# Attention kernel: scores of a step start at a fifth of the next step and run over into the step after it

## The edit

The spread of the scores keeps its length of one whole step and begins at 0.2, so that the last eight of the 38 units (30 to 37, the `TAIL`) are done by PE in the first fifth of the following step, between the maxima 0 to 7 of a newer group, with `values` 3 to 6; `values` 7 follows the second score unit of the next group. The turning of the newer maxima stays ahead of maxima unit 3, behind four of the tail units. ACT does exponentials 30 to 33, then its two placing copies, then exponentials 34 to 37, the new group's exponentials 0 to 29, with the copy of the context behind number 3. The maxima unit that waits for ACT's placing is unit 5, before it was unit 4 (of the two, unit 5 is the one that writes the turned bank again). The turnings of the context and the projection are four units later.

```diff
-        MAX_AT, CTX_AT, TOK_AT, PROJECT_AT = 3, 11, 16, 22
+        MAX_AT, CTX_AT, TOK_AT, PROJECT_AT = 3, 15, 20, 26
...
-        SCORES_FROM = 0.14
+        SCORES_FROM = 0.2
...
-                out.append(first + (1.0 - first) * (at + cost / 2) / total)
+                out.append(first + (at + cost / 2) / total)
...
+        MAXIMA, HEAD, TAIL = range(3)
+        scores_at = spread([n * (hi - lo) + 180 for _, _, n, lo, hi in score_units], SCORES_FROM)
+        FIRST_TAIL = min(w for w, x in enumerate(scores_at) if x >= 1.0)
...
+        mixed += [(x, HEAD, w) if w < FIRST_TAIL else (x - 1.0, TAIL, w) for w, x in enumerate(scores_at)]
         order = [(kind, n) for _, kind, n in sorted(mixed)]
+        PLACE_BEFORE = [n for kind, n in order[order.index((MAXIMA, MAX_AT)):] if kind == TAIL][0]
+        LAST_VALUES_AT, COPY_AT = 1, 3
...
-                if n == MAX_AT + 1 and parts_of(alike(b, hg))[1]:
+                if n == MAX_AT + 2 and parts_of(alike(b, hg))[1]:
                     wait(pe, placed_act, 2 * GROUPS * b + 2 * hg)
...
-                    if kind == 0:
-                        if n == MAX_AT:
-                            if has_ctx:
-                                values(GROUPS * b + (hg - 2), (hg - 2) % GROUPS, KC - 1)
-                            if has_scores:
-                                turn_maxima(b, hg)
+                    if kind == MAXIMA:
+                        if n == MAX_AT and has_scores:
+                            turn_maxima(b, hg)
...
-                    elif has_scores:
-                        scores(n2, before, n)
+                    elif kind == TAIL and has_ctx:
+                        scores(n3, older, n)
                         kc = score_units[n][0]
-                        if kc >= 1 and n == last_of[kc]:
-                            values(n2, before, kc - 1)
+                        if n == last_of[kc]:
+                            values(n3, older, kc - 1)
+                    elif kind == HEAD:
+                        if has_scores:
+                            scores(n2, before, n)
+                            kc = score_units[n][0]
+                            if kc >= 1 and n == last_of[kc]:
+                                values(n2, before, kc - 1)
+                        if n == LAST_VALUES_AT and has_ctx:
+                            values(n3, older, KC - 1)
...
-                if has_ctx:
-                    copy_context(GROUPS * b + (hg - 2))
-                if has_scores:
-                    place_maxima(b, hg)
-                    exps(GROUPS * b + (hg - 1))
+                for w in range(FIRST_TAIL, NS):
+                    if w == PLACE_BEFORE and has_scores:
+                        place_maxima(b, hg)
+                    if has_ctx:
+                        exps(GROUPS * b + (hg - 2), w)
+                for w in range(FIRST_TAIL):
+                    if has_scores:
+                        exps(GROUPS * b + (hg - 1), w)
+                    if w == COPY_AT and has_ctx:
+                        copy_context(GROUPS * b + (hg - 2))
```

More of the change, by code:

```diff
@@ L438, in spread @@
             for cost in costs:
-                out.append(first + (1.0 - first) * (at + cost / 2) / total)
+                out.append(first + (at + cost / 2) / total)
                 at += cost
             return out
-        mixed = [(x, 0, n) for n, x in enumerate(spread([n * (k1 - k0) + 150 for _, n, _, k0, k1 in max_units], 0.0))]
-        mixed += [(x, 1, w) for w, x in enumerate(spread([n * (hi - lo) + 180 for _, _, n, lo, hi in score_units], SCORES_FROM))]
+        MAXIMA, HEAD, TAIL = range(3)
+        scores_at = spread([n * (hi - lo) + 180 for _, _, n, lo, hi in score_units], SCORES_FROM)
+        FIRST_TAIL = min(w for w, x in enumerate(scores_at) if x >= 1.0)
+        mixed = [(x, MAXIMA, n) for n, x in enumerate(spread([n * (k1 - k0) + 150 for _, n, _, k0, k1 in max_units], 0.0))]
+        mixed += [(x, HEAD, w) if w < FIRST_TAIL else (x - 1.0, TAIL, w) for w, x in enumerate(scores_at)]
         order = [(kind, n) for _, kind, n in sorted(mixed)]
+        PLACE_BEFORE = [n for kind, n in order[order.index((MAXIMA, MAX_AT)):] if kind == TAIL][0]
+        LAST_VALUES_AT, COPY_AT = 1, 3
         block = ctx.enter_context(nc.Block())
@@ L552, in step @@
                 n2, before = GROUPS * b + (hg - 1), (hg - 1) % GROUPS
+                n3, older = GROUPS * b + (hg - 2), (hg - 2) % GROUPS
                 if has_max:
@@ L580, in _, with exps @@
         def _(act):
[L581 to L587, removed]
+            def exps(n2, w):
+                kc, h0, heads, lo, hi = score_units[w]
+                wait(act, wide_full, n2 * NS + (w + 1))
+                if lo == 0 and h0 == 0:
+                    wait(act, pv_done, n2 * KC + (kc - 1))
+                src = wide_bank[w % 3][:, 0:heads * (hi - lo)].rearrange("p (h q) -> p h q", h=heads)
+                nc.scalar.activation(probs[kc % 2][:, h0:h0 + heads, lo:hi], src, ACT.Exp).then_inc(exp_done, 1)
             def place_maxima(b, hg):
```

## The computation

```python
q, k, v = jnp.split(jnp.einsum('bsd,de->bse', x, W_qkv), 3, axis=-1)
q = _layernorm(q, q_scale); k = _layernorm(k, k_scale)
...
scores = jnp.einsum('bshd,bthd->bhst', q / jnp.sqrt(Hd), k)      # B=4, S=1024, H=16, Hd=8
scores = jnp.where(future, jnp.finfo(scores.dtype).min, scores)
attn = jax.nn.softmax(scores, axis=-1)
ctx = jnp.einsum('bhst,bthd->bshd', attn, v)
out = jnp.einsum('bsd,de->bse', ctx.reshape(B, S, D), W_out)
```

## The kernel as it stood

| | before |
|---|---|
| median of 3 (lowest to highest), us | 3942.09 (3939.62 to 3942.71) |
| span of the profiled execution, us | 3935.9 |
| PE busy over the span | 3711.3 us (94%) |
| attention steps in the span | about 140 to 700 us |
| PE / DVE / ACT / POOL busy in 220 to 260 us | 37.46 / 31.10 / 26.92 / 6.44 of 40 us |
| mean granted clock in 220 to 260 us | 0.96 |
| maxima reduce on DVE (L653), 608 of them | mean 655 ns |
| exponential on ACT (L587), 608 of them | mean 581 ns |
| diagonal mask on POOL (L622), 128 of them | mean 640 ns |
| start of ACT's placing copies in successive steps, us | 204.01, 238.02, 272.04, 309.01, 342.99 |

### Its profile

One profiled execution on the slowest core, in us unless ns is written; L12 is line 12 of the kernel. 1 busy time (PEld: TensorE's weight loads), 2 busy tenths in 40 slices (PEclk: granted clock), 3 DMA queues, 4 the chain that ended last, 5 costly groups with the idle time before them and its releaser, 6 DMA issues. The chain is left out here.

```text
span 3935.9 us, 173961 instructions
## 1 busy us (share of the span) xinstructions
PE 3711.3 (94%) x65792; PEld 2529.8 (64%) x65792; DVE 3223.8 (82%) x6438; ACT 2892.6 (73%) x5873; POOL 3062.5 (78%) x3927
## 2 busy tenths in 40 slices
PE   4898998699999999999999999999999999999997
PEld 2344443377777777777777777777777777777775
DVE  7777776488888888888888888888888888888885
ACT  4466666477777777777777777777777777777774
POOL 4211111699999999999999999999999999999993
PEclk8798989899999999999999999999999999999998
DMA  2422220322222322223222223222232222222222
GB/s 77 74 37 38 30 34 1 90 67 64 64 64 64 92 64 64 64 64 92 64 64 64 64 73 83 64 64 64 64 92 64 64 64 64 75 64 64 64 65 55
DMA packets 176134, 250.64 MB, mean 64 GB/s; under 512 B 46726, under 2 KB 65796, under 8 KB 175108
## 3 DMA queue, kind: packets, MB, share of 16 engines
q1 hardware_dynamic: 176004, 248.94, 25.8%
HBM read 39.08 MB, written 8.39 MB: 12 GB/s over the span
## 5 line engine op out<-in xcount | busy, mean ns | idle before, releaser
L1059 PE MATMUL w_ring<-w_wqkv,w_xs 128*128 (+1 forms) x2304 | 1154.9, 604 | 22.9 <-DMA w_scales<-in_L_ffn_k_scale 19.3
L1450 POOL TENSOR_TENSOR w_qr<-w_raw,w_tc 128x512 f32<-128x512 f32 x384 | 489.3, 1274 | 164.7 <-PE w_ring L1079 159.1
L1464 POOL TENSOR_TENSOR w_qr<-w_qr,w_qrot 128x512 f32<-128x512 f32 x384 | 572.3, 1490 | 0.0
L1059 PEld LDWEIGHTS w_ring<-w_wqkv,w_xs 128*128 128x128 f32 x2304 | 378.5, 191 | 188.7 <-issue 162.1
L1457 POOL TENSOR_TENSOR w_qrot<-w_raw,w_tc 128x512 f32<-128x512 f32 x384 | 485.9, 1276 | 0.0
L653 DVE TENSOR_REDUCE a_row_max<-a_ring 128x1 f32<-128x512 f32 (+3 forms) x608 | 366.6, 655 | 123.6 <-PE a_ring L480 65.8
L622 POOL TENSOR_SCALAR_AFFINE_SELECT a_probs<-a_probs 128x512 f32<-128x512 f32 x128 | 81.9, 640 | 461.2 <-ACT a_probs L587 461.2
L1135 PEld LDWEIGHTS w_ring<-w_pts,w_vw 64*64 64x64 f32 x24576 | 378.3, 135 | 95.0 <-issue 95.0
L587 ACT ACTIVATE a_probs<-a_wide 128x512 f32<-128x512 f32 (+1 forms) x608 | 310.4, 581 | 159.7 <-PE a_wide L501 157.4
L1250 ACT ACTIVATE w_ksq<-w_ring 128x512 f32<-128x512 f32 x384 | 229.3, 597 | 266.6 <-PE w_ring L1059 266.6
L1135 PE MATMUL w_ring<-w_pts,w_vw 64*64 64x32 f32 x24576 | 400.0, 220 | 5.8 <-issue 4.2
(11 more groups left out here) (158 smaller groups left out, 8662.3 us busy)
## 6 DMA issues: line engine op xcount, KB each, us to landing
w_vw<-w_v SPq DMA_DIRECT2D x1152, 128.0 KB, 2.3
w_vw<-w_v SPq DMA_DIRECT2D x768, 64.0 KB, 2.0
a_q_stack<-q_parts SPq DMA_DIRECT2D x144, 64.0 KB
a_k_stack<-k_parts SPq DMA_DIRECT2D x144, 64.0 KB
w_wqkv<-in_L_ffn_Wqkv SPq DMA_DIRECT2D x6, 1536.0 KB, 6.1
q_parts<-ap_parts SPq DMA_DIRECT2D x8, 384.0 KB, 3.4
k_parts<-ap_parts SPq DMA_DIRECT2D x8, 384.0 KB, 3.5
w_wo<-in_L_ffn_Wo SPq DMA_DIRECT2D x12, 256.0 KB, 3.4
```

What stands on the lines that cost most here:

```text
L1059: nc.tensor.matmul(bank(what, i, u)[:], xs[u][:], rhs, start=True, stop=True).then_inc(done, 1)
L1450: nc.gpsimd.tensor_tensor(by_head(qr[i][:]), by_head(raw[i][:]), wide(table(u, Q_COS)), ALU.mult).then_inc(q_straight[i], 1)
L1464: nc.gpsimd.tensor_tensor(qr[i][:], qr[i][:], qrot[i][:], ALU.add).then_inc(q_added[i], 1)
```

## Forecast, written ahead of the run

PE was taken as the limit in the attention steps, except at each step's start. Waits 29, clock 18 and last step 3, minus 6 for the mask, make 44 us less: 3899 us expected, between 3881 and 3925.

## On the chip

Run time went down by 1.0%.

The kernel after takes 3900.91 us (median of 4 runs, 3897.36 to 3903.42) against 3940.99 us before (median of 4 runs, 3939.62 to 3942.71): a ratio of 0.9899 with a 95% interval of 0.9887 to 0.9911, so 35 to 45 us faster. The profiled span is 3898.5 us against 3935.9 us.

A forecast was written before the change was run, and what follows sets the result against it.

The forecast's parts named there:

- PE is the limit, and its stops at the step's start are on the path: Attention steps: PE busy nearly always except at each step's start, stopping for DVE, then ACT's 2.03 us placing copies.
- The clock falls because of the stop: After the stop PE's granted clock falls to 0.50, back within 4 us; 1.5 us a step, 18 us over 12 boundaries.
- 29 us of waits for ACT and DVE go, 6 us come back for a mask: Over 13 steps, 23.5 us placing and 5.4 us DVE waits go; mask wait behind placing adds 0.4 us a step.
- The long stops where the hardware loop turns round stay: At the turns of the hardware loop, PE's long stops were expected to remain; no size given.
- 3 us in the last score step: In the last score step, tail scores fill PE's 2.36 us placing stop, about 3 us with the splitting ahead.
- The way to the other side: Placing amid exponentials delays wide banks and masks; PE stops 2 to 3 us every step; about 3955 us; slower: 0.04.

## Afterwards

### Why the prediction was right, and where its terms were off

The forecast was 3899 us (3881 to 3925), faster with a chance of 0.90; measured were 3900.91 us. Its terms add up to 44 us less, which from 3942.09 us is 3898 us. The main cause of the 40 us is that PE no longer stops at the start of each attention step while ACT makes its two placing copies of 2.03 us, and that with the stop the fall of TensorE's clock behind it goes too. The number that shows it: with everything of the change kept and only that stop put back, the kernel took 3940.51 us, 39.6 us more than the kernel after and as long as before (ratio 0.9997, 0.9987 to 1.0006).

The figures below are from twelve successive steps in each trace. Two of them hold a turn of the hardware loop; an ordinary step is one with 241 matmul records and no turn.

- **PE is the limit, and its stops at the step's start are on the path.** Right. The change removes no work, yet an ordinary step went from 34.0 to 31.5 us, with PE idle for 1.2 us of it instead of 2.5 us.
- **The clock falls because of the stop, 1.5 us in each of 12 steps, 18 us in all.** The cause was right. Two runs show it: 1.6 us of useless matmuls put into the old stop brought the clock from 0.95 to 1.00 in ordinary steps and made the kernel before 14 to 25 us faster (3921.16 us); the stop put back into the kernel after brought the falls back. The sum came near (PE was busy for 16.4 us less over the twelve steps), but not by equal shares. A fall cost 1.2 us in an ordinary step, and two of the twelve steps had none. 8.9 of the 16.4 us lie in the two steps with the turn and the two behind them, where PE also stopped for 4.5 to 5.4 us at the turn in the kernel before; which of the two stops that part belongs to was not tested. After the stop the granted clock was 0.50, which is 1.2 GHz. The Trainium skill, "TensorE: Matmul & The Clock Gate", section "Wait — 56ns, not 53.3ns?", gives 426.7 ns from start to start of 512-column matmuls at the lower level and 215.7 ns at the full one. The traces agree: before, behind the stop, a 512-column matmul at 241.31 us is followed by the next matmul at 241.73 us, 0.42 us; after, one at 237.05 us by the next at 237.27 us, 0.22 us.
- **29 us of waits for ACT and DVE go, 6 us come back for a mask.** This term was too large: (29 - 6) / 13 is 1.8 us in a step, measured were 1.3 us in the ten steps without a turn. The wait for the mask of the diagonal, whose exponential now comes behind ACT's two placing copies, costs 0.59 us and not 0.4, and a second new wait was not foreseen, 0.4 us for the copy of the context, which ACT now makes behind the fourth exponential of the new group and PE needs soon after.
- **The long stops where the hardware loop turns round stay.** Wrong. The two steps with the turn fell from 40.80 and 41.40 to 35.57 and 35.15 us, more than twice the saving of an ordinary one; PE's idle time in them fell from 7.4 and 6.6 to 3.6 and 3.1 us. That is 7.3 us where the term before had counted 3.5 us for two steps, and it made up for most of what that term missed in the others. At the first turn the stops for issue were 4.16 and 1.22 us before, and one of 2.35 us after. This doesn't hang on the filled stop: over both turns they came to 4.1 to 4.3 us in all three kernels whose scores run over into the next step, that with the stop put back among them, and to 6.4 to 9.9 us in the three whose scores don't. By what means the overrun shortens them stays open.
- **3 us in the last score step.** Wrong. The 2.36 us stop for the placing is gone there, but with no maxima left to do, PE waits 1.73 us for a mask instead, and four tail units and four values of the overrun are left over for this stretch: from ACT's last placing to the windowed part it took 59.3 us against 53.5 us, with 40 matmul records more. This work had left the first step with scores, which became 4.0 us shorter. The forecast had counted neither. All that lies outside the twelve steps, start and end together, gave 39.2 - 36.3 = 2.9 us; that this is near the 3 us is luck.
- **The way to the other side** (the placing in the middle of the exponentials holds up the wide banks and the masks, PE stops there for 2 to 3 us, the clock falls all the same, 3955 us) did not come: behind the turning PE works without a break for longer than the 2.03 us of the placing, and then stops for 0.59 us. That this was near is shown by scores starting at 0.14 of the step instead of 0.2, all else kept: a stop of 1.53 us came back and half of the gain was lost (3920.71 us).

Two rivals for the cause were looked at. The wait for the placing also moved one maxima unit later; that alone gave 3936.07 us (ratio 0.999, 0.9981 to 1.0), about 4 us. And the new order as such, with the stop put back, took as long as before. In its trace the twelve steps were still 7.2 us shorter than before, by the cheaper turns, and the stretch behind the last placing was 8.0 us longer; so 7 of the 36 us that the twelve steps gained belong to the new order itself and not to the filled stop.

The total was nearer than its terms: the stops in ordinary steps gave less than forecast and those in the steps with a turn more, the ordinary falls of the clock less and those around the turns more. That these misses cancelled to within 2 us is luck; that filling the stop and keeping the clock up gave most of the gain was foreseen.

### What to carry to other kernels

In a pipeline whose stages all hang on one short chain at the step's start, let the end of the older stage run over into that gap, and count what must fit: work that doesn't hang on the chain, at least as long as its longest link (here 2.03 us). Price a stop of the matmul engine by the granted clock in the windows behind it too, not by its own length only: here the clock was 16.4 of the 36.3 us that twelve steps gained. Where a stop can't be removed, useless matmuls in it are worth a trial; here they alone gave half of the gain (3921.16 us). Count the ends of the pipeline as well: what runs over in each step is left over behind the last one. And when moving a link between two units of another chain, look at who needs the very next unit; that is where the new wait appears.

### What the runs showed of the hardware

- A stop of 1.8 us in an otherwise full PE was enough for the clock to go to 0.50 for a few microseconds, in eleven of twelve steps; a stop of 1.5 us at nearly the same place left it at 1.00 in ten of twelve. Length alone doesn't decide it. In the kernel before, stops of 0.47 and 1.82 us, with the turning between them, brought the clock down at 274 and 420 us and left it at 1.00 at 457 us, in a step of 32.82 us. With the wait one unit later the stops were 0.60, 0.20 and 1.17 us, none as long as 1.53 us, and the clock went to 0.50 behind them. No limit is drawn from that.
- Adding 14 useless matmuls to each of 15 steps, in the stop of the kernel before, made it 0.5% faster (ratio 0.995, 0.9937 to 0.9964).
- The turn of the hardware loop cost a step 6.8 us before and 4.1 us after (40.80 - 33.98 and 35.57 - 31.52), with nearly the same number of matmul records (242 and 243, against 241 in the ordinary step). Part of that is the clock, which was 0.88 and 0.95 in these steps.
